# First cross attention of a six-stage kernel: context of the first batch in column halves, key and value pieces three places ahead, last reciprocal in halves, statistics of two tiles before the last batch is normalized

## What was changed

The first batch's context comes in column halves behind the key weights; the value weights follow, and ScalarE and VectorE split in that order. A Sqrt on a dummy tile stands at ScalarE's start, and 15 warm-up products instead of 20 at TensorE's. Transposes of the norm come after piece 5. Piece 8 (of batch 1) stands ahead of the first scores, 9 and 10 behind them, and every later pair of pieces three places ahead of before. Splits of the context run one step earlier, limits one step later, the normalization of batch b - 1 in step 3 instead of 0 of batch b. The last normalization is in halves of heads, with the projection waiting for each, and seven warm products stand ahead of it. The residual sum of tiles 0 and 1 and their statistics stand before the last normalization, and the next stage takes statistics only of tiles 2 and 3.

```diff
...
-    def vector_stats(self, step, src):
+    def vector_stats(self, step, src, first=0):
         c, nc = self.c, self.c.nc
-        for j in range(TT):
+        for j in range(first, TT):
...
+        AHEAD = 3
+        ahead = lambda b, j: [m for m in range(PIECES * (b + 1) + 2 * j + AHEAD, PIECES * (b + 1) + 2 * j + AHEAD + 2)
+                              if m < PIECES * B]
...
-            sp.dma_start(wkv[:], wkvT_d.rearrange("(c p) o -> p c o", p=P)).then_inc(wkv_in, 16)
-            for c in range(DC):
-                load_chunk(0, c)
+            w_d = wkvT_d.rearrange("(c p) o -> p c o", p=P)
+            sp.dma_start(wkv[:, :, 0:D], w_d[:, :, 0:D]).then_inc(wk_in, 16)
+            for h in range(2):
+                half = slice(512 * h, 512 * h + 512)
+                sp.dma_start(ctxT[:, :, half], ctxT_d[0, :, half].rearrange("(c p) s -> p c s", p=P)
+                             ).then_inc(ctx_in[h], 16)
+            sp.dma_start(wkv[:, :, D:2 * D], w_d[:, :, D:2 * D]).then_inc(wv_in, 16)
...
+            act.wait_ge(ident_ready, 1)
+            A.activation(dummy[:], ident[:, 0:1], ACT.Sqrt)
...
-            for n in range(1, 4):
-                evict(0, n)
+            for m in range(2, 6):
+                evict(m)
             norm.scalar_transposed(act)
-            evict(0, 4)
-            evict(0, 5)
             for c in range(DC):
                 split(1, c)
-            evict(0, 6)
-            evict(0, 7)
+            evict(6)
+            evict(7)
...
             queries(0)
+            evict(PIECES)
             act.wait_ge(w_in, 32)
             squares(0)
+            evict(PIECES + 1)
             squares(1)
+            evict(PIECES + 2)
...
-                        evict(b + 1, 2 * j)
-                        evict(b + 1, 2 * j + 1)
-                    if j in (1, 2) and b + 2 < B:
-                        split(b + 2, j - 1)
+                    for m in ahead(b, j):
+                        evict(m)
+                    if j < DC and b + 2 < B:
+                        split(b + 2, j)
...
+                for i in range(parts):
+                    heads = slice(4 // parts * i, 4 // parts * i + 4 // parts)
+                    step(V.reciprocal(den[:, heads, :], den[:, heads, :]))
+                    V.tensor_tensor(oT[:, heads, b, :], num[:, heads, :], den[:, heads, :], ALU.mult
+                                    ).then_inc(o_ready, 1)
...
+                        remainder(b + 2, j)
+                    if j == 2 and b + 1 < B:
+                        limits(b + 1)
+                    if j == 3 and b > 0:
                         normalize(b - 1)
-                    if j == 1 and b + 1 < B:
-                        limits(b + 1)
-                    if j in (2, 3) and b + 2 < B:
-                        remainder(b + 2, j - 2)
-            normalize(B - 1)
+            residual(0)
+            dve.wait_ge(x_out, 1)
             for j in range(2):
-                dve.wait_ge(y_psum, j + 1)
-                V.tensor_tensor(x[:, 2 * j:2 * j + 2, :], x[:, 2 * j:2 * j + 2, :],
-                                core.bank(4 + j).rearrange("p (j d) -> p j d", d=D), ALU.add).then_inc(x_out, 1)
+                V.bn_stats(core.stats[:, j, :], x[:, j, :])
+            normalize(B - 1, 2)
+            residual(1)
...
-                pe.wait_ge(o_ready, 2 * j + 2)
                 for i in range(4):
+                    pe.wait_ge(o_ready, 2 * j + 2 + (j == TT - 1 and i >= 2))
...
-            core.warm(7, 20)
+            core.warm(7, 15)
             pe.wait_ge(w_lo, 1)
-            for n in range(4):
-                piece(0, n)
-            norm.tensor(pe, 0)
-            for n in range(4, PIECES):
-                piece(0, n)
+            for m in range(6):
+                piece(m)
+            norm.tensor_turn(pe)
+            piece(6)
+            piece(7)
+            pe.wait_ge(norm.xnT, DC)
             pe.wait_ge(w_in, 32)
             for c in range(DC):
                 for k in range(DC):
                     last = t.matmul(core.bank(2 + c), wq[:, k, c * P:(c + 1) * P], core.xnT[:, k, :],
                                     start=k == 0, stop=k == DC - 1)
                 last.then_inc(q_psum, 1)
+            piece(PIECES)
             scores(0)
             scores(1)
+            piece(PIECES + 1)
+            piece(PIECES + 2)
...
-                        piece(b + 1, 2 * j)
-                        piece(b + 1, 2 * j + 1)
-                    else:
+                    for m in ahead(b, j):
+                        piece(m)
+                    if b == B - 1:
                         if j == 0:
                             pe.wait_ge(wo_in, 64)
                             pe.wait_ge(kv_ready, PIECES * B)
                         if j < 3:
                             project(j)
             denominators(B - 1)
+            core.warm(0, 7)
             project(TT - 1)
...
-            norm.vector(dve, step)
+            norm.vector(dve, step, 2)
...
```

More of the change, by code:

```diff
@@ L124, in vector_stats, with vector_norm @@
             step(nc.vector.bn_aggr(c.meanvar[:, j, :], c.stats[:, j, :]), j == TT - 1)
-    def vector_norm(self, eng, step, src, dst, eps, ready):
+    def vector_norm(self, eng, step, src, dst, eps, ready, first=0):
         c, nc = self.c, self.c.nc
-        self.vector_stats(step, src)
+        self.vector_stats(step, src, first)
         nc.vector.tensor_scalar(c.vareps[:], c.meanvar[:, :, 1], eps, None, ALU.add).then_inc(self.var, 1)
@@ L138, in vector_norm, with vector @@
                                     ALU.subtract, ALU.mult).then_inc(ready, 1)
-    def vector(self, eng, step):
+    def vector(self, eng, step, first=0):
         c, nc = self.c, self.c.nc
-        self.vector_norm(eng, step, c.x, c.xn, LN_EPS, self.xn)
+        self.vector_norm(eng, step, c.x, c.xn, LN_EPS, self.xn, first)
         self.vector_transposed(eng)
@@ L167, in tensor, with tensor_turn @@
         c.warm(7, warm)
+        self.tensor_turn(eng)
+        eng.wait_ge(self.xnT, DC)
+    def tensor_turn(self, eng):
+        c, nc = self.c, self.c.nc
         for j in range(TT):
@@ L173, in tensor @@
             last.then_inc(self.xnT_psum, 1)
-        eng.wait_ge(self.xnT, DC)
 def product3(nc, out, a, b, start, stop, skip=False):
@@ L217, in xattn0 @@
         mask_u8 = sb("mask_u8", [P, KT, T], U8)
+        dummy = sb("dummy", [P, 1])
         floor = sb("floor", [P, 1])
@@ L226, in xattn0 @@
         oT = sb("oT", [P, 4, B, T])
-        x_in, wkv_in, w_in, const = sem("x_in"), sem("wkv_in"), sem("w_in"), sem("const")
+        x_in, wk_in, wv_in, w_in, const = sem("x_in"), sem("wk_in"), sem("wv_in"), sem("w_in"), sem("const")
         pool_step, dve_step = sem("pool_step"), sem("dve_step")
@@ L239, in xattn0 @@
         o_ready, y_psum, x_out = sem("o_ready"), sem("y_psum"), sem("x_out")
+        split_count = lambda b, c: 2 * DC + DC * (b - 1) + c + 1
         norm = Norm(core, "a")
         ident, x = core.ident, core.x
+        AHEAD = 3
+        ahead = lambda b, j: [m for m in range(PIECES * (b + 1) + 2 * j + AHEAD, PIECES * (b + 1) + 2 * j + AHEAD + 2)
+                              if m < PIECES * B]
         block = ctx.enter_context(nc.Block())
@@ L265, in _ @@
                 for c in range(DC):
-                    sp.wait_ge(hi_ready, DC * (b - 1) + c + 1)
-                    sp.wait_ge(lo_ready, DC * (b - 1) + c + 1)
+                    sp.wait_ge(hi_ready, 2 * DC if b == 1 else split_count(b - 1, c))
+                    sp.wait_ge(lo_ready, 2 * DC if b == 1 else split_count(b - 1, c))
                     load_chunk(b, c)
@@ L296, in _, with split_first @@
             A = nc.scalar
+            def split_first(h, c):
+                half = slice(512 * h, 512 * h + 512)
+                act.wait_ge(ctx_in[h], 16)
+                A.copy(ctx_hi[0][:, c, half], ctxT[:, c, half]).then_inc(hi_ready, 1)
             def split(b, c):
@@ L309, in queries, with evict @@
                                  scale=pairmask[:, g:g + 1]).then_inc(qd_ready, 1)
-            def evict(b, n):
-                act.wait_ge(kv_psum, PIECES * b + n + 1)
+            def evict(m):
+                b, n = m // PIECES, m % PIECES
+                act.wait_ge(kv_psum, m + 1)
                 bank = core.bank(4 + n % 2)
@@ L337, in squares @@
                              scale=HD ** -0.5).then_inc(p_ready, 1)
[L339 to L343, removed]
+            act.wait_ge(ident_ready, 1)
+            A.activation(dummy[:], ident[:, 0:1], ACT.Sqrt)
+            act.wait_ge(wk_in, 16)
+            A.copy(wkv_hi[:, :, 0:D], wkv[:, :, 0:D]).then_inc(w_hi, 1)
+            for h in range(2):
+                for c in range(DC):
+                    split_first(h, c)
+            act.wait_ge(wv_in, 16)
+            A.copy(wkv_hi[:, :, D:2 * D], wkv[:, :, D:2 * D]).then_inc(w_hi, 1)
+            evict(0)
+            evict(1)
             norm.scalar_std(act)
-            for n in range(1, 4):
```

(80 more changed lines are left out.)

## What the kernel has to compute

```python
def _L0_xattn_ref(iQ, iK, mask, Wq, Wkv, Wo, nbias):
    def sparse_norm(scores, nbias):
        t = jax.nn.relu(scores + nbias[0])
        t = t * t
        return t / (t.sum(-1, keepdims=True) + IEPS)
    rq = (iQ @ Wq.T).reshape(b, q, H, ADIM)
    kv = (iK @ Wkv.T).reshape(b, s, 2, H, ADIM)
    rk, rv = (kv[:, :, 0], kv[:, :, 1])
    scores = jnp.einsum('bqhd,bshd->bhqs', rq, rk) / sqrt(ADIM)
    scores = jnp.where(mask[:, None, :, :], jnp.float32(-1e+32), scores)
    attn = sparse_norm(scores, nbias)
    o = jnp.einsum('bhqs,bshd->bqhd', attn, rv).reshape(b, q, H * ADIM)
    return o @ Wo.T
...
x = x + _L0_xattn_ref(_layernorm(x, axis=-1), ctx_1024, mask_BxSxS2_bk0, L0_xattn_Wq, L0_xattn_Wkv, L0_xattn_Wo, L0_xattn_nbias)
x = x + _L0_attn_ref(_layernorm(x, axis=-1), ...)
```

## The kernel as it stood

| | |
|---|---|
| Median of 3 runs | 1057.94 us (1055.94 to 1062.13) |
| Profiled execution | 1060.44 us, span 1058.7 us |
| TensorE busy | 989.5 us, 93% of the span |
| First stage | about 0 to 204 us; next stage's statistics start at 204.45 |
| TensorE idle in 10 to 40 us | 0.05, 0.78, 0, 1.77, 2.38, 0 us per 5 us; granted clock 1.00, but 0.58 in 30 to 35 and 0.74 in 35 to 40 |
| TensorE in 40 to 180 us | busy throughout, clock 1.00 |
| Four pieces at the start | from 10.05 to 15.87 us, 1.46 each |
| Warm-up products at the start | 40 records in 7.25 us from 1.60 |
| Product for the queries | 3.59 us |
| Scores of a pair, outputs of a pair | 1.17 us, 1.10 us |
| Clamps of a pair (VectorE) | 2.48 us |
| Normalization (VectorE) | 0.42 + 1.75 + 0.42 us |
| Two steps of the last batch, start to start | 185.82 to 190.07, 4.25 us |

### Profiler output for the unedited kernel

The page is one execution under the profiler, slowest core; times in us unless marked ns, Lnnn a source line. Parts: engine busy times, 40 slices in busy tenths (PEclk is TensorE's granted clock), DMA queues, the critical chain, the costliest instruction groups (busy, mean ns, idle before and its releaser), DMA issues. The chain is left out here.

```text
span 1058.7 us, 20860 instructions
## 1 busy us (share of the span) xinstructions
PE 989.5 (93%) x8710; PEld 814.5 (77%) x8710; DVE 567.9 (54%) x809; ACT 493.3 (47%) x696; POOL 175.0 (17%) x169
## 2 busy tenths in 40 slices
PE   8899999787789998899999999999999988959997
PEld 7788888664569995689999999999999966537554
DVE  4578776676634434665555555556564612176222
ACT  5677776252346653544545454544445421402221
POOL 2000000104304433011111111111111101320000
PEclk9899999899779999999999999999999999977999
DMA  5121110112013314021111111111130001988990
GB/s 163 45 66 45 48 45 3 27 34 64 1 51 92 96 40 159 4 78 40 41 41 40 40 40 40 40 40 40 40 119 0 1 1 33 292 287 222 300 303 20
DMA packets 55205, 81.47 MB, mean 77 GB/s; under 512 B 5073, under 2 KB 44578, under 8 KB 55138
## 3 DMA queue, kind: packets, MB, share of 16 engines
q1 hardware_dynamic: 55138, 80.49, 24.5%
HBM read 79.96 MB, written 0.52 MB: 76 GB/s over the span
## 5 line engine op out<-in xcount | busy, mean ns | idle before, releaser
L181 PE MATMUL ps<-f_pT_hi,f_cN_hi 128*128 128x256 f32 x512 | 145.4, 284 | 2.4 <-DVE f_pT_lo L1699 2.4
L181 PE MATMUL ps<-f_pT_hi,f_cN_lo 128*128 128x256 f32 x512 | 144.7, 283 | 0.0
L181 PE MATMUL ps<-f_pT_lo,f_cN_hi 128*128 128x256 f32 x512 | 144.7, 283 | 0.0
L1446 ACT ACTIVATE e_pr<-ps,e_negmax 128x1024 f32<-128x1024 f32 x64 | 71.5, 1118 | 129.8 <-DVE e_negmax L1451 127.5
L1699 DVE TENSOR_TENSOR f_pT_lo<-ps,f_pT_hi 128x1024 fp32r<-128x1024 f32 x64 | 78.3, 1224 | 81.7 <-ACT f_pT_hi L1647 81.6
L181 PE MATMUL ps<-e_cT_hi,e_qb_hi 128*128 128x512 f32 x256 | 105.6, 413 | 0.0
L1647 ACT CAST f_pT_hi<-ps 128x1024 fp32r<-128x1024 f32 x64 | 65.1, 1017 | 84.7 <-PE ps L1736 84.6
L404 DVE SCALAR_TENSOR_TENSOR a_u<-ps,a_floor,a_cap 128x1024 f32<-128x1024 f32 x64 | 79.2, 1279 | 46.7 <-PE ps L485 46.7
L181 PEld LDWEIGHTS ps<-f_pT_hi,f_cN_hi 128*128 128x128 f32 x512 | 97.8, 191 | 4.4 <-DVE f_pT_lo L1699 2.6
L181 PE MATMUL ps<-e_cT_hi,e_qb_lo 128*128 128x512 f32 x256 | 100.6, 393 | 0.0
L181 PE MATMUL ps<-e_cT_lo,e_qb_hi 128*128 128x512 f32 x256 | 99.9, 390 | 0.0
(11 more groups left out here) (373 smaller groups left out, 2039.2 us busy)
## 6 DMA issues: line engine op xcount, KB each, us to landing
k_w<-in_L_ffn_W SPq DMA_DIRECT2D x30, 1024.0 KB, 13.6
a_ctxT<-in_ctxT SPq DMA_DIRECT2D x16, 512.0 KB, 3.7
d_w<-in_L_ffn_w SPq DMA_DIRECT2D x32, 256.0 KB, 2.7
e_rawT<-in_ctxT SPq DMA_DIRECT2D x8, 1024.0 KB, 5.1
e_raw<-in_ctx SPq DMA_DIRECT2D x8, 1024.0 KB, 5.6
k_b<-in_L_ffn_b SPq DMA_DIRECT2D x14, 256.0 KB, 12.1
e_wq<-in_L_xattn_w_q SPq DMA_DIRECT2D x1, 1024.0 KB, 5.3
e_wk<-in_L_xattn_w_k SPq DMA_DIRECT2D x1, 1024.0 KB, 7.8
```

The costliest lines, as they stand in the source:

```text
L181: last = nc.tensor.matmul(out, a[i], b[j], start=start and n == 0, stop=stop and n == 2, skip_group_check=skip)
L1446: nc.scalar.activation(pr[:, p % NPR, :], core.ps[p % 2][:], ACT.Exp, bias=negmax[:, p:p + 1], accum_out=total[:, p:p + 1]).then_inc(exp_r ...
```

## Measured

Run time went up by 0.72%.

The changed kernel took 1067.7 us (median of 4 runs, 1065.5 to 1070.87) against 1057.82 for the kernel before (1055.94 to 1062.13): 1.0072 times as long, 95% interval 1.004 to 1.0104. It was forecast at 1047.4. The profiled execution took 1070.87 us.

The account below looks back on a forecast made before the run. TensorE was taken to set the pace in steady state, with chains at both ends of the stage. Gains of 5.7 + 2.2 + 2.3 + 0.3 = 10.5 us from 1057.82 gave 1047.4 us, between 1043.5 and 1052.5.

Parts of the forecast that it names:

- the ends of the stage: Start and end of the stage: chains where all gains fall, 10.5 us in sum; between them TensorE idles nowhere.
- The rival that was named: Step j = 3: clamps plus normalization fill 5.1 us, outputs wait 1.5 us in seven batches; 1060 us; slower 0.02, within 0.5% 0.11.
- The start: Up to the second step's scores: first piece at 7.2 us, those scores at 34.2 instead of 39.88; 5.7 us.
- the fillers: Pieces around the first scores fill gaps of 1.5 and 2.6 us, so the clock need not fall; about 2.4 us.
- Fewer pieces at the end: Last two batches: three pieces (4.4 us) are missing, TensorE waits for the clamps; half credited, 2.2 us.
- The tail: End of the stage: projection in halves during the second reciprocal, warm products keeping some clock, 2.3 us; early statistics 0.3 us.
- early statistics: Statistics of two tiles taken early: at most 0.7 us, but the next stage's warm-up precedes its transposes; 0.3 us.

## Review

### Why the prediction was wrong

**Main cause.** The forecast said that nothing but the ends of the stage would move, because TensorE paces the middle. That step failed. In the changed kernel TensorE is idle for 9.4 of the 120 us from 40 us on, in the kernel before for none. A piece is a product of a batch's context, which ScalarE first splits and of which VectorE then takes the remainder. Running the pieces three places ahead makes the first piece of batch b + 2 due at the end of step 2 of batch b instead of in step 0 of the next batch. The change brought the splits of that context from steps 1 and 2 to 0 and 1, and the remainders from steps 2 and 3 to 0 and 1 as well. So the last remainder stands in the step of its split, ends at about the time of need and blocks the clamps meanwhile. A batch grew from 21.0 to 23.3 us. With the normalization put back into step 0, the changed kernel still took 136.8 us from the scores of step 0 of batch 0 to those of batch 6; with the context converted in time as well (both splits in step 0, both remainders in step 1) it took 125.7 (the kernel before: 128.0). So 11.1 us of the stage are the price of late context. By whole-kernel times: with the normalization in step 0 and the remainders a step later, the kernel took 1.0000 of the time before; with the context converted early enough added, and still three pieces ahead, 0.9907, and with two ahead and the later conversion, 0.9912. In each of the last two a batch takes 21.0 us again.

The price has two ways of being paid, by the placing of the remainder. In the step of its split it stops VectorE (3 us idle with clamps queued behind), which makes 6.83 us of the 5.16 between the scores of steps 2 and 3. One step later the clamps come on time but the piece itself waits 1.1 us in each batch, and it is 6.5 us. This agrees with the Trainium skill, PSUM — Partial Sum Buffer, section Engine vs sequencer instructions, by which the queues of ScalarE and VectorE are strictly first in, first out. The kernel before, with split and remainder put in the same steps and the normalization and limits behind them, took 1.0299 of its time.

**The rival that was named.** The way to the other side was said to be the normalization behind the clamps in step 3, at 1060 us in all and unlikely. It was real: with nothing but the normalization put back into step 0, the changed kernel went from 1.0072 to 0.9996 of the time before. Its mechanism was mis-sized, though. The forecast put it at 1.5 us in each of seven batches. In batches 1 to 5 it cost 2.3 us in all (0.5 us a batch in which the first outputs wait for the normalized batch before). The larger part, 5.4 us, fell in the last two batches, where no pieces are left to fill TensorE. There TensorE waits 1.9 us for clamps with the normalization in either place. With the normalization in step 3 another 1.5 us for the normalized batch follow, and then a granted clock of 0.55 in the 5 us from 190 us, towards the lower level of 1.2 GHz, so that scores of two neighbouring steps were 8.71 us apart instead of 4.49. About 2.6 us of that are the clock. It fell there in both profiled kernels with the normalization in step 3, and in one of the four changed kernels with it in step 0. The forecast's range had neither this nor the late context.

**The start.** A gain of 5.7 us by the scores of the second step was forecast; it was 4.1. The first piece came at 7.87 us instead of 7.2, since half the context was there only at 5.78, and a later piece waited 1.07 us for the eviction of keys. That eviction stood in ScalarE's queue behind the square root of the norm of x, which waited 2.45 us for VectorE's statistics, and these for x, which landed late (0.97 us of waiting). With the context converted earlier the kernel has the same start; there VectorE did not wait for x, no piece waited for an eviction, and the gain was 5.4. Of the five profiled executions with this start, the gain was 5.3 to 5.4 us in the three in which x came in time and 4.1 and 4.6 in the two in which it came late. So the term varies with the landing of x, which the forecast left out. That the fillers keep the clock up was right: the granted clock is 1.00 in 30 to 40 us, and was 0.66.

**Fewer pieces at the end.** A gain of 2.2 us was credited. In the changed kernel the stretch from the scores of step 0 of batch 6 to the last scores became 2.3 us longer instead (32.07 against 29.74). With the normalization in step 0 and the remainders later it was 27.47, 2.3 us shorter, so the term was right once the rival was out of the way and the clock stayed. With the context converted earlier, where the granted clock fell to 0.67 in this stretch, it was 28.88, only 0.9 shorter.

**The tail.** Halves, projection and early statistics were forecast at 2.6 us together. From the last scores to the next stage's statistics the changed kernel took 12.74 us against 14.38, and 12.00 with the normalization in step 0 and the remainders a step later. The next stage's warm-up was said to hide the early statistics. It took 2.92 us instead of 4.75, with the clock at full speed (1.00 in 200 to 220 us, before 0.79; whether the seven warm products or the shorter wait kept it up was not tried apart), and the first transposes followed 2.92 us after the statistics instead of 4.60. The eight transposes ended 4.33 us after the statistics instead of 5.64, and the statistics behind the second stage came 38.40 us after these instead of 39.71. So this adds 1.3 us to the 1.6, 2.9 in all, a little more than forecast. How the 1.3 divide between the clock and the early statistics was not tried apart.

**The sum.** 10.5 us were forecast. With the two misplacements repaired (normalization in step 0, context converted earlier, pieces still three ahead) the stage ended 8.6 us earlier in the profile: 5.4 from the start, 0.9 from the fewer pieces at the end, 2.4 from the tail. The whole kernel was 8.5 us faster than the one before on the same chip (1052.54 against 1061.06). The forecast's gains were largely there. The sum lacked what the moves cost in the part of the stage that it took as unchanged.

### What to carry to other kernels

A producer that is moved ahead brings forward the due date of everything it reads. For each input, find the step in which it is now needed and the step in which each engine delivers it, before the stretch between is called unchanged. An item that waits in an engine's queue should stand a step behind what it waits for, and nothing urgent should stand behind it. Where filler work is used up earlier, look at what else was moved into the bare steps: waits there can cost clock as well.

### What the runs showed of the hardware that was not expected

The granted clock does not follow from the idle time of one stretch alone. In the run with the context converted earlier, TensorE was busy 3.08 us of 5 in one window and the clock fell in the next:

```profile
170.00:175.00 5.00, 3.08 (x135) 2.67 (x131) 3.61 (x4) 3.55 (x5) 0.00 (x0) 0.99 0.02 5
175.00:180.00 5.00, 5.00 (x79) 4.09 (x74) 4.48 (x4) 2.37 (x3) 0.00 (x0) 0.67 0.01 3
```

With the normalization alone put back, the same steps of the last batches had as little work and the same wait of 1.93 us for clamps, and the clock stayed, as it also did with the remainders a step later besides:

```profile
180.00:185.00 5.00, 3.04 (x107) 2.57 (x105) 4.75 (x5) 3.50 (x5) 0.00 (x0) 1.00 0.02 5
185.00:190.00 5.00, 5.00 (x126) 4.25 (x130) 3.80 (x4) 3.61 (x4) 0.00 (x0) 1.00 0.01 3
```

In the first case the two steps were 6.09 us apart, in the other 4.49, so 1.6 us hung on it. The Trainium skill, Advanced Engine Details and Errata, section Clock Domains, says that the array's clock is gated to 1.2 GHz when idle. The fall after the idle stretch agrees; that it is absent in the other run shows that such a stretch can pass without it. What decides between the two, these runs leave open.

Also left open: why the remainders one step later do not show in the time of the whole kernel once the normalization is back in step 0 (1060.53 us with both, 1060.57 with the normalization alone, medians of ten). In the profiles each alone shortened the stage (by 7.2 and 8.9 us), and both together by 11.1. The parts say why these do not add up. In the middle the normalization saved 2.3 us alone but 0.9 beside the later remainders; at the end of the stage (from batch 6 on) the later remainders saved 1.4 us alone and nothing beside the normalization; and the start differs by up to 1.3 us between these executions by the landing of x. But 2.2 us remain in the profiles that the medians don't have. The profiled execution with both was the fastest of its ten (1056.21 us), so it may not stand for the others.
